# Attention mask: 128 columns of every tile added on DVE, 1920 on POOL, none on PE

## What was changed

Before, SP loads a mask tile once POOL has masked the iteration before last and PE has begun on it. After, POOL adds the first 1920 columns of every tile, and DVE the last 128, ahead of the score pass of that tile and behind the moves of an older head; PE's mask matmuls and their identity are gone, and the load of a mask tile waits for the last score pass that read the buffer.

```diff
-    PE_MASKED = 0
-    PE_FROM = seq // 2
+    DVE_FROM = seq - P
...
                     if it >= 2:
                         sp.wait_ge(masked.sem, masked.at((it - 1) * HG - 1))
-                        sp.wait_ge(qk_done.sem, qk_done.at((it - 2) * HG))
+                        sp.wait_ge(scored.sem, scored.at((it - 1) * HG - 1))
                     sp.dma_start(mask[:, j], mask_v[it // NT // NG, it % NT]).then_inc(mask_in[j].sem, 16)
...
-                    part = scores[:, n % SLOTS, 0:pool_cols(n)]
-                    pool.tensor_tensor(part, part, mask[:, it % 2, 0:pool_cols(n)], ALU.add).then_inc(masked.sem, 1)
+                    part = scores[:, n % SLOTS, 0:DVE_FROM]
+                    pool.tensor_tensor(part, part, mask[:, it % 2, 0:DVE_FROM], ALU.add).then_inc(masked.sem, 1)
...
-                    if s == PE_MASKED:
-                        pe.wait_ge(mask_in[j].sem, mask_in[j].at(body))
...
                         last = pe.matmul(ps_s[:, c * MM:(c + 1) * MM], queries[j][0:KROWS, h, :], keys[gp][h][0:KROWS, c * MM:(c + 1) * MM],
-                                         start=True, stop=(c + 1) * MM <= pool_cols(s))
-                        if (c + 1) * MM > pool_cols(s):
-                            last = pe.matmul(ps_s[:, c * MM:(c + 1) * MM], ident16[:], mask[:, j, c * MM:(c + 1) * MM],
-                                             start=False, stop=True)
+                                         start=True, stop=True)
...
             def _(dve):
                 def score(n):
                     part = scores[:, n % SLOTS]
+                    it = n // HG
+                    if n % HG == 0:
+                        dve.wait_ge(mask_in[it % 2].sem, mask_in[it % 2].at(it // 2))
+                    dve.wait_ge(bias_in[n % SLOTS].sem, bias_in[n % SLOTS].at(n // SLOTS))
+                    rest = scores[:, n % SLOTS, DVE_FROM:seq]
+                    dve.tensor_tensor(rest, rest, mask[:, it % 2, DVE_FROM:seq], ALU.add)
+                    dve.drain()
                     dve.wait_ge(masked.sem, masked.at(n))
                     dve.wait_ge(qk_done.sem, qk_done.at(n))
```

More of the change, by code:

```diff
@@ L538, in attend @@
         neg_top = k.sb("neg_top", [P, HG])
-        ident16 = k.sb("ident16", [P, P], BF16)
         ctxT = k.sb("ctxT", [P, 2, P])
@@ L551, in attend @@
         masked = k.count("masked")
-        ident16_ready = k.sem("ident16_ready")
         qk_done, scored, exp_done = k.count("qk_done"), k.count("scored"), k.count("exp_done")
@@ L562, in pv_at @@
             return p - PV_LAG + 1
-        def pool_cols(n):
-            return PE_FROM if n % SLOTS == PE_MASKED else seq
         def near(n):
@@ L722, in group @@
                             step((i + base) * BODY + s, s, gp, False, pair, i + base)
-                pe.wait_ge(ident16_ready, 1)
                 for gp in range(2):
@@ L748, in move @@
                     dve.tensor_copy(probsT[:, unit(n, c)], ps_t[:, bank].rearrange("p (i m) -> p i m", m=P)).then_inc(moved_dve.sem, 1)
-                dve.tensor_copy(ident16[:], ident[:]).then_inc(ident16_ready, 1)
                 dve.wait_ge(wo_hi, 1)
```

## The program it belongs to

```python
scores = jnp.einsum('bhqd,bhkd->bhqk', q / math.sqrt(HEAD_DIM), k)
scores = scores + attention_bias                 # float32, (2, 16, 2048, 2048)
scores = jnp.where(src_mask, -jnp.inf, scores)   # mask (2, 1, 2048, 2048)
probs = jax.nn.softmax(scores, axis=-1)
ctx = jnp.einsum('bhqk,bhkd->bhqd', probs, v)
```

## Baseline

| What | Value |
|---|---|
| Time, median of 3 (lowest to highest) | 4214.85 us (4208.83 to 4218.61) |
| The profiled execution's own time / its span | 4215.78 us / 4213.8 us |
| Granted TensorE clock, mean of the span | 0.979 |
| Busy over the span: PE, DVE, ACT, POOL | 4026.4 (96%), 2813.4 (67%), 2381.1 (57%), 2376.4 us (56%) |
| POOL in 600 to 1200 us, within attention | 587.64 of 600 us busy |
| DMA in the same stretch | 0.95 busy, 335 GB/s |
| DVE score pass (L741), 400 to 2300 us | 482 times, 208.6 us idle before it |
| POOL mask add (L640), 400 to 2300 us | 484 times, 49.7 us idle before it |

### One profiled run, no edit

One profiled execution on the slowest core, in us unless ns is written; L12 is line 12 of the kernel. 1 busy time (PEld: TensorE's weight loads), 2 busy tenths in 40 slices (PEclk: granted clock), 3 DMA queues, 4 the chain that ended last, 5 costly groups with the idle time before them and its releaser, 6 DMA issues. The chain is left out here.

```text
span 4213.8 us, 88830 instructions
## 1 busy us (share of the span) xinstructions
PE 4026.4 (96%) x35668; PEld 3260.8 (77%) x35732; DVE 2813.4 (67%) x3675; ACT 2381.1 (57%) x3410; POOL 2376.4 (56%) x987
## 2 busy tenths in 40 slices
PE   6996999999999999999999988999999999999967
PEld 4885888888888788878888766888888888888843
DVE  5664888888888888888888764434344344554436
ACT  3554888888888788888888742223323211311113
POOL 1114999999999899999999602222222011121106
PEclk9998999999999999999999999999999999999978
DMA  5888999999999899998998672001001200210032
GB/s 204 296 287 303 336 343 324 348 333 334 340 333 344 303 332 334 338 337 312 326 336 324 220 252 69 20 21 41 20 21 50 78 21 21 100 38 30 11 114 80
DMA packets 296593, 871.70 MB, mean 207 GB/s; under 512 B 37732, under 2 KB 120676, under 8 KB 227748
## 3 DMA queue, kind: packets, MB, share of 16 engines
q1 hardware_dynamic: 283236, 845.74, 57.0%
q10 hardware_dynamic: 11952, 19.93, 1.4%
q0 software_dynamic: 1168, 3.02, 0.2%
HBM read 759.54 MB, written 109.05 MB: 206 GB/s over the span
## 5 line engine op out<-in xcount | busy, mean ns | idle before, releaser
L640 POOL TENSOR_TENSOR scores<-scores,mask 128x2048 f32<-128x2048 f32 (+1 forms) x512 | 1961.0, 3875 | 125.9 <-DMA scores<-in_fside_Bx16xSxS 125.5
L741 DVE CUSTOM_DVE_ANT_0 scores<-ps_s,scores 128x2048 f32<-128x2048 f32 x512 | 1173.3, 2292 | 243.6 <-PE ps_s L655 145.7
L665 PE MATMUL ps_t<-ident,scores 128*128 128x128 f32 x8192 | 1095.5, 277 | 0.7 <-DVE probsT L748 0.7
L665 PEld LDWEIGHTS ps_t<-ident,scores 128*128 128x128 f32 x8192 | 921.9, 141 | 168.4 <-ACT probsT L775 62.5
L767 ACT ACTIVATE scores<-scores,neg_top 128x2048 f32<-128x2048 f32 x512 | 1027.0, 2006 | 37.3 <-DVE neg_top L741 27.8
L1263 ACT ACTIVATE act_out<-up,b 128x512 f32<-128x512 f32 x256 | 176.0, 688 | 976.8 <-PE up L127 976.6
L655 PE MATMUL ps_s<-keys,queries 96*128 96x512 f32 x2048 | 624.5, 425 | 48.6 <-DVE neg_top L741 18.4
L748 DVE COPY probsT<-ps_t 128x512 f32<-128x512 f32 x1024 | 660.5, 686 | 7.2 <-PE ps_t L665 7.1
L775 ACT ACTIVATE probsT<-ps_t 128x512 f32<-128x512 f32 x1024 | 551.9, 589 | 33.0 <-PE ps_t L665 21.2
L700 PE MATMUL ps_pv<-probsT,values 128*32 128x128 f32 x16384 | 556.0, 276 | 1.1 <-DVE probsT L748 0.9
L700 PEld LDWEIGHTS ps_pv<-probsT,values 128*32 128x32 f32 x16384 | 418.6, 109 | 87.7 <-issue 87.3
(11 more groups left out here) (311 smaller groups left out, 5086.1 us busy)
## 6 DMA issues: line engine op xcount, KB each, us to landing
scores<-in_fside_Bx16xSxS SPq DMA_DIRECT2D x512, 1024.0 KB, 7.3
mask<-scratch_mask SPq DMA_DIRECT2D x128, 512.0 KB, 7.9
queries<-scratch_q SPq DMA_DIRECT2D x384, 64.0 KB, 3.4
keys<-scratch_k SPq DMA_DIRECT2D x96, 256.0 KB, 7.3
scratch_q<-parts SPq DMA_DIRECT2D x64, 256.0 KB, 4.5
scratch_k<-parts SPq DMA_DIRECT2D x64, 256.0 KB, 3.0
scratch_mask<-mask_rows SPq DMA_DIRECT2D x32, 512.0 KB, 5.0
xin<-in_x SPq DMA_DIRECT2D x8, 1024.0 KB, 7.1
```

Of the source, the lines that this page charges most:

```text
L640: pool.tensor_tensor(part, part, mask[:, it % 2, 0:pool_cols(n)], ALU.add).then_inc(masked.sem, 1)
L665: last = pe.transpose(ps_t[:, bank, i * P:(i + 1) * P], scores[:, slot, kt * P:(kt + 1) * P], ident[:])
L741: dve.tensor_tensor_reduce(out=part, in0=ps_s[:], in1=part, scale=-1.0, scalar=-LOW, op0=ALU.add, op1=ALU.min, accum_out=neg_top[:, n % HG ...
```

## Timing with the edit

The edit cost 10.6% of the run time.

The change makes the kernel slower: 4674.07 us (median of 4, 4634.42 to 4704.96) against 4213.36 us before (median of 4), a ratio of 1.106 (95% interval 1.101 to 1.112). The profiled execution took 4704.96 us, the longest of the four, with a span of 4703.0 us. It is over 1.5% above the fastest, so the ratio is taken from the other three, whose median is 4657.79 us.

The account below looks back on a forecast made before the run. POOL, busy nearly all the time, was to bound attention in lockstep with DVE: 3.86 us plus half to all of 0.29 per head. Taking 4.02 against 3.90 us added 61 us over 512 heads: 4275 us, range 4190 to 4400.

Parts of the forecast that it names:

- The mechanism: In attention, DVE's add and POOL's pass, both with inputs in SBUF, exclude each other for whole instructions; POOL's pass takes 3.86 us.
- the size: In attention, lockstep makes a head 4.0 to 4.15 us against 3.90, 51 to 128 us more over 512 heads.
- lockstep: Per attention head, POOL's 3.86 us pass and about half to all of DVE's 0.29 us add run in turn.
- a missed boundary: DVE's add just missing the end of a POOL pass loses up to a whole pass, which later slack must absorb.
- The 29 us from PE's mask matmuls: Dropping PE's mask matmuls, in one head of eight, takes 0.46 us off 64 heads and gives back 29 us.
- strongest rival: DVE's add falls into POOL's start-up and hides in the 0.34 us gap: 4186 us; chance of faster overall 0.23.
- the prediction's count: Attention heads before the change: seven of 3.85 us and one of 4.31 average 3.90 us.

## Afterwards

### Why the prediction missed

The main cause: the DVE add and the POOL mask pass exclude each other for whole instructions, because the add reads two SBUF tensors while POOL's pass reads SBUF too, and DVE stands waiting for up to a POOL pass of 3.9 us in about three heads of ten. In the changed kernel the 512 adds took 525.5 us where 145 would do, and the kernel 4674 us against 4213. With an instruction of the same length (284 ns) at the same place that reads one SBUF tensor (the mask of those 128 columns left out), it took 4212.1 us; with nothing but such a two-input add and a drain put into the kernel before, it took 4794 us (a single run).

- **The mechanism was right.** The prediction read the exclusion from a later stage, where a DVE instruction with two SBUF tensors held a tiny POOL copy for 2.18 us and a POOL operation held a DVE subtraction for 0.4 us, and expected it here. All 165 adds of the changed kernel that took over 0.35 us, the held ones, end 0.15 us behind the end of a POOL pass. What POOL's pass reads was not varied. The Trainium skill, "SBUF — State Buffer", section "Who interferes with whom", says that a DVE instruction with two SBUF inputs contends with a GpSimd instruction that reads SBUF, and one with at most one SBUF input does not, outside the modes that use both ports; these runs agree on both halves for this stage, with adds of 0.28 to 3.95 us against one-input instructions of 0.281 to 0.295 us.
- **The step that failed is the size.** The prediction took DVE and POOL to go in lockstep, with POOL's pass and half to all of a 0.29 us add in a row, 4.0 to 4.15 us per head, which made 51 to 128 us in all, and put a missed boundary at nothing, as "later slack must absorb" it. Both terms were mis-sized. In lockstep the add costs next to nothing: it slips in between two passes at 0.28 us, POOL's passes that begin beside an add take 3.935 us against 3.859 for the others (400 to 2300 us), and DVE goes round in 3.91 us, as with the one-input instruction. The cost lies in the heads out of step, 120 of 393 in 400 to 2300 us, 2.25 us beyond the 0.28 in each: 270 us of 1900, and 380 us over the whole span. No slack takes it up, since the score pass that the add holds is what PE's next key matmuls and ScalarE's exponential wait for: PE's weight loads for these matmuls waited 245.6 us for it, where before they had waited 0.5 us. What a missed boundary costs stood in the trace of the kernel before: in the feed-forward a DVE subtraction with two SBUF tensors, 0.693 us in the median, took up to 4.955 us beside a POOL pass of 4.621 us.
- **The lockstep does not last, because a held add breaks it again, in two ways.** The held score passes and transposes are what SP's next loads wait for; POOL then pauses until a bias lands and starts again out of step with DVE. In 400 to 2300 us it paused 81 times, 363.3 us in all, against 30 times and 53.9 us with the one-input instruction, and 77 of the 120 held adds (187 us of the 270) met the first pass behind a pause. The other way is PE's clock: while PE waits for a held score pass it idles, and in 48 stretches, 222 us in all, its granted clock was 1.2 and not 2.4 GHz (2 stretches and 14 us with the one-input instruction). Behind 2.34 us of such idle time twelve transposes took 2.63 us instead of 1.48, and DVE's move of their result came 1.29 us late, and with it the next add. Of the other 43 held adds 40 came during such a stretch or within 4 us behind it. The order of these events is read from the trace; no run kept the pauses or the clock away while an add was held.
- **The prediction did not see SP's part.** The changed mask load waits for the end of a score pass, and the queries and bias of four heads stand behind it in SP's order. With a third mask buffer, which takes nearly all of that wait off, the kernel took 4495 us, 163 us less than the changed kernel's 4658 us (median of three); POOL's pauses became shorter and the adds took 220 us beyond their own time, not 380. With no instruction to hold, the same late load costs nothing (4212.1 us). It is an amplifier, not a cause.
- **The 29 us from PE's mask matmuls did not come through either.** The prediction's strongest rival had the add fit into DVE's gap of 0.34 us, so that these 29 us would show. The add took 0.28 us as estimated, but another 0.21 us went by between it and the score pass, behind the drain and the waits. That fills the gap: 3.91 us per head, against 3.90 on average before by the prediction's count, so the kernel without the exclusion came out where it had started, at 4212 us and not at 4186.
- **What is left over.** The adds took 380 us beyond their own time, and the profiled execution became 489 us longer. With the third mask buffer it was 220 us held and 278 us longer, with the extra add in the kernel before 480 us held and 579 us longer, so some 60 to 110 us more go with it each time. PE's mean granted clock in 600 to 1200 us, 1.00 before (2.4 GHz), was 0.93 after, a mean of stretches at 2.4 and at 1.2 GHz, with PE idle for 90 of 600 us; whether that makes up the rest was not tried.

### What to carry to other kernels

A short DVE instruction with two SBUF inputs beside a long-running POOL pass costs up to that whole pass, not its own length. Before moving work to DVE, count its SBUF inputs and ask whether POOL is busy at that moment; an instruction of the same length with one SBUF input was free here. One input is no guarantee, though: some one-input casts of the feed-forward were held as well (next section). Where two engines share such a thing, don't size it by the lockstep: ask what sets the phase again (here a late bias load), and how far the waiting engine's chain is from being the critical one.

### What the runs showed of the hardware

A waiting DVE add gets in at POOL's pass boundary, though the next pass is ready to start: in four passes back to back (15.55 us, 3.89 us each) three adds took their 0.28 us. Over 400 to 2300 us the 287 passes with an add at their start took 3.935 us on average, the other 109 took 3.859. So DVE is not starved by a POOL that never pauses; it waits for at most one pass (the longest add took 3.952 us, where POOL's passes take 3.912 on average).

A DVE instruction with one SBUF tensor can be held too. In the feed-forward of the kernel before, a cast of 128x512 float32 values from SBUF to SBUF took 0.428 us in the median and up to 4.831 us (shortest, median and longest in ns):

```profile
L1336 DVE CAST a2hi<-act_out x85: 407/428/4831, 2582.9 to 4018.7; 128x512 fp32r<-128x512 f32 x85
```

The longest began while a POOL pass of 4.882 us was running and ended 0.285 us behind its end. The one-input batch statistics and the score pass never were; what sets the cast apart was not tried.

A drain and the waits behind it left 0.21 us between a 0.28 us DVE instruction and the next, with nothing else to wait for in 418 of 481 heads of the kernel with the one-input instruction (400 to 2300 us). In a gap of 0.34 us that was more than there was room for. How the 0.21 us divide between the drain and the waits was not tried.
